# First two row tiles normalised between the weight chunks, and half of the weight splitting moved from the projection into the stage before it

**Profile.** One profiled execution on the slowest core, in us unless ns is written; L12 is line 12 of the kernel. 1 busy time (PEld: TensorE's weight loads), 2 busy tenths in 40 slices (PEclk: granted clock), 3 DMA queues, 4 the chain that ended last, 5 costly groups with the idle time before them and its releaser, 6 DMA issues. The chain is left out here.

```text
span 1380.0 us, 29656 instructions
## 1 busy us (share of the span) xinstructions
PE 1286.5 (93%) x10194; PEld 901.1 (65%) x10194; DVE 1089.9 (79%) x2255; ACT 1005.5 (73%) x2253; POOL 678.9 (49%) x610
## 2 busy tenths in 40 slices
PE   7898887989999879999999999999998699999997
PEld 5776444544445358888888788888887244444553
DVE  6998899889873478888888688888886977777771
ACT  3666987886455568899988799989995566666661
POOL 1000731111137477777777777777773344444441
PEclk9899999999999999999999999999999899999999
DMA  7786485443364679999999999999999477777743
GB/s 257 238 303 212 147 311 194 159 168 131 110 228 169 240 260 394 387 365 377 355 381 366 378 406 384 372 351 348 381 367 352 153 186 191 190 187 188 192 109 53
DMA packets 110549, 363.62 MB, mean 263 GB/s; under 512 B 20204, under 2 KB 20988, under 8 KB 110148
## 3 DMA queue, kind: packets, MB, share of 16 engines
q0 software_dynamic: 66048, 225.15, 46.4%
q1 hardware_dynamic: 40996, 135.71, 28.3%
q10 hardware_dynamic: 3360, 0.91, 0.3%
HBM read 299.78 MB, written 72.85 MB: 270 GB/s over the span
## 5 line engine op out<-in xcount | busy, mean ns | idle before, releaser
L1786 PE MATMUL sum_ps<-xg,wgt 128*128 128x256 f16 x4992 | 560.9, 273 | 16.7 <-DMA xg<-d_xp,tables 8.6
L1757 ACT ACTIVATE wgt<-hot,tables 128x128 f16<-128x128 f16 x1664 | 502.0, 388 | 73.2 <-DVE hot L1701 64.6
L1786 PEld LDWEIGHTS sum_ps<-xg,wgt 128*128 128x128 f16 x4992 | 472.6, 98 | 73.6 <-DMA xg<-d_xp,tables 9.3
L1682 POOL DMA_INDIRECT xg<-d_xp,tables x404 | 418.2, 1035 | 127.1 <-issue 116.7
L1555 PE MATMUL xp_ps<-acc 128*128 128x512 f16 x1152 | 265.1, 381 | 9.5 <-DVE acc L1110 5.3
L1741 DVE TENSOR_TENSOR acc<-sum_ps,acc 128x1024 f32 x220 | 268.9, 1222 | 1.8 <-issue 1.6
L2184 PE MATMUL fmm_ps<-xg,tables 128*128 128x512 f16 x1200 | 263.1, 379 | 1.4 <-DVE tables L2013 1.4
L2184 PEld LDWEIGHTS fmm_ps<-xg,tables 128*128 128x128 f16 x1200 | 117.3, 98 | 137.9 <-issue 1.9
L1555 PEld LDWEIGHTS xp_ps<-acc 128*128 128x128 f16 x1152 | 108.4, 98 | 127.1 <-DVE acc L1145 5.1
L1712 DVE TENSOR_TENSOR wgt<-hot,tables 128x512 f16<-128x512 f16 x416 | 157.5, 418 | 0.0
L1740 DVE TENSOR_TENSOR zsum<-z_ps,zsum 128x8 f32 x220 | 36.3, 165 | 100.3 <-PE z_ps L1796 99.2
(11 more groups left out here) (326 smaller groups left out, 1601.4 us busy)
## 6 DMA issues: line engine op xcount, KB each, us to landing
d_xnT<-acc SPq DMA_DIRECT2D x25, 512.0 KB, 3.7
tables<-d_lo SPq DMA_DIRECT2D x40, 320.0 KB, 4.2
own_row<-d_own SPq DMA_DIRECT2D x25, 512.0 KB, 4.6
wdT<-in_x_dram SPq DMA_DIRECT2D x24, 512.0 KB, 5.1
acc<-d_xnT SPq DMA_DIRECT2D x24, 512.0 KB, 5.4
d_xp<-acc SPq DMA_DIRECT2D x24, 512.0 KB, 2.7
d_own<-acc SPq DMA_DIRECT2D x24, 512.0 KB, 4.1
xr<-in_x_dram SPq DMA_DIRECT2D x24, 512.0 KB, 6.4
```

What stands on the lines that cost most here:

```text
L1682: nc.gpsimd.indirect_dma_start(out=xg[s][u][:, :, :].rearrange("p a n -> p (a n)"), out_offset=None, in_=d_xp, in_offset=bass.IndirectOffs ...
L1757: last = nc.scalar.activation(wgt[k % WB][:, u, h, :], hot[k % TURN][:, u, :], ACT.Copy, scale=col(numT[:, h, :], u, q))
L1786: last = nc.tensor.matmul(sum_ps[s][:, h * C:(h + 1) * C], w[:, u, a * HEADS + h, :], x[u][:, b, h * C:(h + 1) * C], start=(u == 0 and h % ...
```

**Timings so far.**

| | us |
|---|---|
| time, median of 3 runs (1379.0 to 1384.03) | 1379.49 |
| the profiled execution: its time, and its span | 1381.68, 1380.0 |
| busy in the whole span: TensorE, VectorE, ScalarE, GpSimd | 1286.5, 1089.9, 1005.5, 678.9 |
| first stage | 0 to about 131 |
| the eight reductions over the chunks of W (L509) on VectorE | 18.56 to 27.65, 9.09 busy |
| first normalisation of a tile on ScalarE (L645) | begins at 35.25 |
| busy in 60 to 70: TensorE, VectorE, ScalarE | 9.59, 9.67, 6.87 |
| busy in 140 to 150: TensorE, VectorE, ScalarE | 7.14, 9.06, 9.94 |

**Computes.**

```python
def layer(x, src, dst, W, att_src, att_dst, gnn_bias, ffn_weight, ffn_bias):
    h = layernorm(x)                         # x: 3125 x 1024
    xp = (h @ W).reshape(N, 4, 256)
    a_src = einsum('nhc,hc->nh', xp, att_src)
    a_dst = einsum('nhc,hc->nh', xp, att_dst)
    e = leaky_relu(a_src[src] + a_dst[dst], 0.2)   # 50000 edges, and one loop for each node
    alpha = exp(e - segment_max(e, dst)[dst]) / segment_sum(...)[dst]
    x = x + relu(segment_sum(xp[src] * alpha, dst) + gnn_bias)
    xq, wq = blocks of 32 of layernorm(x) and ffn_weight, rounded to a 6-bit grid and scaled back
    return x + xq @ wq.T + ffn_bias
```

**Patch.** VectorE's reductions over the chunks of W, before in one row of eight, are spread: two before the digits of the destinations, three after the first tile's turn, three after the third's; the moments of tile 0 come before the one-hot matrix `hot_hi`. ScalarE normalises tiles 0 and 1 between its copies of chunks 5, 6 and 7, and TensorE transposes tile 0 before the folded attention vectors. The largest magnitudes are spread to all partitions during the turns of tiles 2 to 4, the weight's scale is computed after turn 5, and ScalarE's `w_top`, eight of them, runs in turns 6, 8, ..., 20. The hardware loops of VectorE and ScalarE over the turns are written out. In the projection the `w_top` of its beginning are gone, and `x_top(1)` and `set_bias(1)` stand earlier.

```diff
--- before.py
+++ after.py
@@ -262,7 +262,8 @@
         g[k] for k in ("src_hi", "largest", "low", "w_scale", "own_scale", "half_scale", "bias_row", "w_scale_x"))
     has, start_i, last_i, ntile128, step_i, ntile_i = (
         g[k] for k in ("has", "start_i", "last_i", "ntile128", "step_i", "ntile_i"))
-    xp_scale, xp_inverse, d_lo = g["xp_scale"], g["xp_inverse"], g["d_lo"]
+    xp_scale, xp_inverse, d_lo, w16 = g["xp_scale"], g["xp_inverse"], g["d_lo"], g["w16"]
+    parted = {6 + 2 * c: c for c in range(KC)}
     CH = KCOLS // P
     MIDDLES = (P, ET - 1 - P)
     XS = 4
@@ -331,6 +332,7 @@
         largest_ready = sem("largest_ready")
         most_turned, most_row_ready, most_spread = g["most_turned"], g["most_row_ready"], g["most_spread"]
         w_powers = sem("w_powers")
+        w_high = sem("w_high")
         src_lo_ready = sem("src_lo_ready")
         src_lo_turned = sem("src_lo_turned")
         src_lo_kept = sem("src_lo_kept")
@@ -485,6 +487,14 @@
                                                op0=ALU.mult, op1=ALU.mult).then_inc(rstd_ready, 1)
 
 
+            def part(c):
+
+                dve.wait_ge(w_in[c], 16)
+                return nc.vector.tensor_reduce(out=part_max[:, c:c + 1], in_=w[:, c, :], axis=AX.X, op=ALU.max,
+                                               apply_absolute_value=True)
+
+            part(0)
+            part(1)
             dve.wait_ge(dst_in, 16 * 3)
             own.link(nc.vector.tensor_scalar(digit[:, :], dst1[:, :], P - 1, None, ALU.bitwise_and))
             own.link(nc.vector.tensor_copy(dlo[:, :, :], digit[:, :].unsqueeze(2).to_broadcast([P, HPAD, 2])))
@@ -500,26 +510,28 @@
                     out=out.rearrange("p c (n b) -> p c n b", b=2), in0=digits.unsqueeze(2).to_broadcast(shape),
                     in1=iota_b[:, 0:width].rearrange("p (n b) -> p n b", b=2).unsqueeze(1).to_broadcast(shape), op=ALU.is_equal)
 
+            stat(0, 0, 0)
             hots(hot_hi[:, :, :], dhi[:, :, :], HPAD, 32).then_inc(hi_ready, 1)
 
-            stat(0, 0, 0)
-
-            for c in range(KC):
-                dve.wait_ge(w_in[c], 16)
-                last = nc.vector.tensor_reduce(out=part_max[:, c:c + 1], in_=w[:, c, :], axis=AX.X, op=ALU.max,
-                                               apply_absolute_value=True)
-            dve.wait_ge(bias8_in, 16)
-            nc.vector.tensor_reduce(out=bias_most[:, :], in_=bias8[:, :], axis=AX.X, op=ALU.max, apply_absolute_value=True)
-            own.link(last)
-            own.link(nc.vector.tensor_reduce(out=largest[:, 0:1], in_=part_max[:, :], axis=AX.X, op=ALU.max))
-            nc.vector.tensor_scalar(largest[:, 1:2], bias_most[:, :], 2.0 ** -9, largest[:, 0:1], ALU.mult, ALU.max)
-            nc.vector.memset(zero_t[:, :], 0.0)
-            dve.wait_ge(wa_kept, 1)
-            nc.vector.tensor_reduce(out=largest[:, 2:3], in_=wa[:, :, 0:HEADS].rearrange("p c v -> p c v"), axis=AX.XY, op=ALU.max,
-                                    apply_absolute_value=True).then_inc(largest_ready, 1)
-            dve.wait_ge(most_turned, 1)
-            own.link(nc.vector.tensor_reduce(out=most[:, :], in_=small_ps[0:3, 2 * P:3 * P], axis=AX.X, op=ALU.max))
-            nc.vector.tensor_scalar(most_row[:, :], ident[0:3, 0:3], most[:, :], None, ALU.mult).then_inc(most_row_ready, 1)
+            def largest_of_all():
+
+                dve.wait_ge(bias8_in, 16)
+                nc.vector.tensor_reduce(out=bias_most[:, :], in_=bias8[:, :], axis=AX.X, op=ALU.max, apply_absolute_value=True)
+                for c in range(5, KC):
+                    last = part(c)
+                own.link(last)
+                own.link(nc.vector.tensor_reduce(out=largest[:, 0:1], in_=part_max[:, :], axis=AX.X, op=ALU.max))
+                nc.vector.tensor_scalar(largest[:, 1:2], bias_most[:, :], 2.0 ** -9, largest[:, 0:1], ALU.mult, ALU.max)
+                nc.vector.memset(zero_t[:, :], 0.0)
+                dve.wait_ge(wa_kept, 1)
+                nc.vector.tensor_reduce(out=largest[:, 2:3], in_=wa[:, :, 0:HEADS].rearrange("p c v -> p c v"), axis=AX.XY, op=ALU.max,
+                                        apply_absolute_value=True).then_inc(largest_ready, 1)
+
+            def most_of_all():
+
+                dve.wait_ge(most_turned, 1)
+                own.link(nc.vector.tensor_reduce(out=most[:, :], in_=small_ps[0:3, 2 * P:3 * P], axis=AX.X, op=ALU.max))
+                nc.vector.tensor_scalar(most_row[:, :], ident[0:3, 0:3], most[:, :], None, ALU.mult).then_inc(most_row_ready, 1)
 
             def one_hot(b, s):
 
@@ -555,17 +567,21 @@
                                                op0=ALU.mult, op1=ALU.mult).then_inc(rstd_ready, 1)
                 one_hot(t, s)
 
-            with dve.Fori(0, TURNS - 1) as i:
-                back = own.enter(i, XS * (STAT_LINKS + ROOT_LINKS))
-                for j in range(XS):
-                    turn(i, j)
-            own.leave(back, TURNS - 1)
-            for j in range(XS):
-                turn(TURNS - 1, j, last=True)
+            for t in range(TILES - 1):
+                turn(t // XS, t % XS, last=(t // XS == TURNS - 1))
+                if t == 0:
+                    for c in range(2, 5):
+                        part(c)
+                if t == 2:
+                    largest_of_all()
+                if t == 3:
+                    most_of_all()
+                if t == 5:
+                    dve.wait_ge(most_spread, 1)
+                    power_scale(nc, own, small_ps[:, 3 * P:3 * P + 1], low[:, 0:1], w_scale[:, :], w_inverse[:, :], 13)
+                    dve.sem_inc(w_powers, 1)
             root(TILES - 1, 0)
 
-            dve.wait_ge(most_spread, 1)
-            power_scale(nc, own, small_ps[:, 3 * P:3 * P + 1], low[:, 0:1], w_scale[:, :], w_inverse[:, :], 13)
             power_scale(nc, own, small_ps[:, 3 * P + 1:3 * P + 2], low[:, 1:2], xp_scale[:, :], xp_inverse[:, :], 4)
             power_scale(nc, own, small_ps[:, 3 * P + 2:3 * P + 3], low[:, 0:1], g["table_scale"][:, :], g["table_inverse"][:, :], TABLE_TOP)
             nc.vector.tensor_scalar(w_scale_x[:, :], w_scale[:, :], ROW_SCALE, None, ALU.mult)
@@ -671,27 +687,34 @@
                 nc.scalar.activation(wT[c % 2][:, :], tr_ps[c % 2][:, :], ACT.Copy).then_inc(wT_kept, 1)
                 if c >= 1:
                     keep_wa(c - 1)
-                if c == KC // 2:
+                if c == 3:
                     root(0, 0)
+                if c == 5:
+                    root(1, 1)
+                    norm(0, 0)
+                if c == 7:
+                    root(2, 0)
+                    norm(1, 1)
             keep_wa(KC - 1)
+            tile(0, 0, None)
             act.wait_ge(wa_turned, 1)
             nc.scalar.activation(wa[:, :, :].rearrange("p c v -> p (c v)"), small_ps[:, 0:KC * 2 * HEADS], ACT.Copy).then_inc(wa_kept, 1)
 
 
-            def turn(t, j, n, first=None):
+            def turn(t, j, n):
                 root(t + 1, (j + 1) % 2)
                 norm(t, j)
-                if first is None or first >= 1:
-                    tile(t - 1, (j + 1) % 2, n)
-                if first is None or first >= 2:
-                    keep(t - 2, j % 2)
-
-            for t in range(XS):
-                turn(t, t, 16 if t == 3 else None, first=t)
-            with act.Fori(1, TURNS) as i:
-                for j in range(XS):
-
-                    turn(XS * i + j, j, 16 * (2 * i + (j - 1) // 2))
+                tile(t - 1, (j + 1) % 2, n)
+                keep(t - 2, j % 2)
+
+            def w_top(c):
+                nc.scalar.activation(w16[:, c, 0, :], w[:, c, :], ACT.Copy, scale=w_scale[:, :]).then_inc(w_high, 1)
+
+            for t in range(2, TILES - 1):
+                turn(t, t % XS, 16 * ((t - 3) // 2 + 1) if t >= 3 else None)
+                if t in parted:
+                    act.wait_ge(w_powers, 1)
+                    w_top(parted[t])
             norm(TILES - 1, 0)
             tile(TILES - 2, 1, 16 * (TILES // 2 - 1))
             keep(TILES - 3, 0)
@@ -741,12 +764,6 @@
                 if c + 1 < KC:
                     turn_w(c + 1)
                 apply_w(c)
-            pe.wait_ge(waT_kept, KC)
-            for c in range(KC):
-                last = nc.tensor.transpose(small_ps[:, c * 2 * HEADS:(c + 1) * 2 * HEADS], waT[:, c * P:(c + 1) * P],
-                                           ident[0:2 * HEADS, 0:2 * HEADS])
-            last.then_inc(wa_turned, 1)
-
             def tile(t, s):
 
                 pe.wait_ge(xn_ready, t + 1 + XS)
@@ -776,18 +793,27 @@
                 logit(t, s)
 
 
+            tile(0, 0)
+            pe.wait_ge(waT_kept, KC)
+            for c in range(KC):
+                last = nc.tensor.transpose(small_ps[:, c * 2 * HEADS:(c + 1) * 2 * HEADS], waT[:, c * P:(c + 1) * P],
+                                           ident[0:2 * HEADS, 0:2 * HEADS])
+            last.then_inc(wa_turned, 1)
+            pe.wait_ge(hi_ready, 1)
+            tile(1, 1)
```

(33 more changed lines are left out.)

**Effect.** Slower: a run takes 0.67% more time than it did.

| | before | after |
|---|---|---|
| median of 10 runs, us | 1379.43 (1378.9 to 1384.03) | 1388.27 (1386.98 to 1392.62) |
| ratio after to before, with its 95% interval | | 1.0067 (1.0053 to 1.008) |
| span of the profiled execution | 1380.0 | 1388.4 |
| projection begins (first IOTA of GpSimd) | 131.00 | 143.08 |
| aggregation begins (first product of its main line) | 490.4 | 500.5 |

The change made the kernel slower, by 8.8 us. The first stage ends 12.1 us later. The projection then takes 2.0 us less (357.4 from its beginning to the aggregation's, against 359.4), and the aggregation 1.6 us less. The first stage isn't slow all along: at tile 3 it is 1.9 us ahead, at tile 24, the last, 12.1 us behind. The loss lies between.

A forecast was written before the change was run, and what follows sets the result against it. VectorE was taken to set the pace where the change acts, TensorE's 3.28 us per turn leaving nothing more. 1379.5 - 4.7 (first stage) - 3 (projection) = 1371.8 us, with 8 chances in 10 for 1367 to 1377.

The forecast's parts named there:

- its sum for the first stage: First stage: front 1.5 us and written-out turns 3.4 us, with up to 0.2 us delay per `w_top`, together about 4.7 us gained.
- The front, 1.5 us by the fourth turn: First stage before the turns: filling two VectorE waits, less new waits opened, nets 1.5 us gained by the fourth turn.
- The two waits, 7.9 us: VectorE's front: waits of 4.19 us for destinations and 3.66 us for attention vectors, to be filled by reductions and first tiles' turns.
- The turns written out, 3.4 us: First stage's turns over tiles: 3.46 us each in the hardware loop, 3.26 written out; some 17 more turns gain 3.4 us.
- ScalarE's eight splits fit into the turns: First stage's turns: eight `w_top` of 1.06 us fit on ScalarE, busy 6.87 of 10 us, delaying up to 0.2 us each.
- The projection's first tile, 3 us: Projection's beginning: without `w_top`, VectorE's wait of 2.16 us and a little more goes and full ScalarE is relieved; 3 us gained.
- The way to the other side: First stage: `w_top` delays eight turns by 1 us each, chunk copies stall 4 us more; about 1384 us. Slower by over 0.5%: 0.04.
- the later stages keep what is gained: After the first stage: each stage begins when the one before it ends, so gains carry through to the total.

**Why the prediction was wrong.**

The prediction was 1371.8 us, 7.6 less than the 1379.43 of before; measured were 1388.27, 8.8 more.

**The main cause, which the prediction missed.** The change also moves two small steps of VectorE into its turns over the tiles: taking the largest of the magnitudes that TensorE has transposed, after turn 3, and the scale of W from what TensorE has spread to all partitions, after turn 5. Both need an answer of TensorE, and TensorE's program gives it only behind a turn of its own that VectorE's last turn has just begun to feed. VectorE stood idle 6.48 and 5.89 us for them, ScalarE and TensorE starved behind it, and TensorE was granted 0.67 to 0.84 of its clock in the stretches from 40 to 80 us, where the kernel before had 1.00 from 50 us on. The lower clock lengthened the waits in turn: TensorE's turn ahead of the first answer took 5.8 us, and one at full clock is 3.3. With these steps placed so late that their answers had already come, and all else as changed, the waits were gone, the first stage ended at 128.9 us instead of 143.1, and the kernel took 1377.39 us: 10.9 less, and 0.998 (0.9967 to 0.9992) of the kernel before. With the scale alone asked for early, so that one wait of 3.9 us was left, it took 1381.55. The prediction's step that failed is its sum for the first stage, a gain of "about 4.7 us": it has no term for the two moved steps, and so puts at nothing what waiting for their answers costs. The stage lost 12.1 us.

**The front, 1.5 us by the fourth turn: right in size.** It said that two waits of VectorE would be filled and new ones opened, among them one for the row of tile 0. That one measured 4.97 us, and tile 3 was normalised at 44.39 instead of 46.27, 1.9 us ahead. The two waits, 7.9 us, weren't all of VectorE's idle time in that stage, as it had them, but under half (18.6 us idle of 131). It didn't name 2.1 us of waits of the first two reductions for their chunks of W, nor the hole of 3.1 us in TensorE's work behind the three reductions after the third tile's turn.

**The turns written out, 3.4 us: wrong.** It took 3.26 us for a written-out turn and 3.46 for one in the loop, from three rows at the loop's end. The readings are right, but they don't hold for long. In the kernel before, a row of x landed 4.9 us after its issue (median) and one whose way was followed was read 5.2 us after it, which leaves some 0.3 us to spare, an estimate; that the few fast turns in the rows lived on them is argued, not shown. With the loops written out in the kernel before, and nothing else, five waits for x came up, twenty turns took 67.6 us against 67.7, and the kernel took 0.9998 (0.9987 to 1.0009) of the time before.

**ScalarE's eight splits fit into the turns: right.** With them put back into the projection, both waits of VectorE kept, the first stage ended no earlier (144.3 us against 143.1), and the kernel took 1391.38 us.

**The projection's first tile, 3 us: right in kind, a little too large.** It took 18.7 us instead of 21.1, 2.4 less, and the stage as a whole 2.0 less.

**The way to the other side** that it named, `w_top` delaying each turn to 1384 us, was not what happened; slower it was, and by more, through another wait. Without the two waits, the profiled execution ended its first stage 2.1 us earlier than that of before and its projection was 3.4 us shorter, but the aggregation took 1.4 us more and the medians differ by only 2.6 us. The aggregation, which no change touches, took 575.0 to 579.6 us in the six profiled executions; by that scatter, single profiles don't settle a gain of 2 us, and that the later stages keep what is gained holds only within it.

**What to carry to other kernels.**

A step that asks another engine for an answer has two places, one in each program, and its price depends on both: before moving it, find what stands ahead of the answer in the other engine's order, and whether the asking engine itself feeds that. Here a step of 0.3 us cost 6.5 because VectorE asked after turn 3 for what TensorE gives after its turn 2, and nothing once it asked after turn 5. And a shorter period read from two or three turns holds for long only if what feeds them can keep it: compare the time from a load's issue to its use with the time that it takes to land.

**What the runs showed of the hardware.**

Here a stall of VectorE was paid twice: its own length, and then turns at TensorE's lower clock. In three stretches with TensorE busy 5.51 to 5.95 of 10 us the granted clock was 0.66, 0.67 and 0.84, where without the waits it was 1.00 with 9.87 busy, and the eight transposes of 1.09 us took 1.94 behind holes of 3.1 to 4.5 us. After the second wait the stretch of 70 to 80 us, with TensorE busy 9.92 of 10, was still at 0.71. With hardware loops of VectorE and ScalarE a turn took 3.46 us, and written out 3.26 to 3.29 where nothing had to be waited for, by the distance of the one-hots, and the longer program cost nothing that the time shows (0.9998 of before with the loops written out).
